# Windowed-attention layers of a decoder: another order of the tail, halved transposes, one more bank, weights in three loads

### What does this kernel compute?

```python
def attn_layer(x, Wqkv, qs, ksc, Wo):            # x (2, 512, 128), 16 heads of 64
    q, k, v = split_heads(x @ Wqkv)
    q = l2norm(q) * qs; k = l2norm(k) * ksc
    q = q * cos * scale + rotate_half(q) * sin * scale
    k = k * cos / scale + rotate_half(k) * sin / scale
    return local_attention(q, k, v) @ Wo         # each query sees the 32 keys before it and itself

def ffn_layer(x, g, bln, W1, b1, W2, b2):
    a, gate = split(layernorm(x) * g + bln @ W1 + b1)     # 341 and 341
    return a * gelu(gate) @ W2 + b2

for i in range(6):
    x = attn_layer(shift_tokens(x), ...) + x
    x = ffn_layer(shift_tokens(x), ...) + x
```

### What does the change do?

The tail puts the q product of the next unit ahead of the values product of pair 6 and its k product behind it, and the output product of pair 6 behind the q and k products of pair 1. The up product of the third chunk goes to bank 2 instead of bank 7. The last piece of V is projected in step 0 instead of step 1. A transpose of 128 x 128 becomes two of 64 rows each, one in each half of the array's rows, with 64 columns of the identity as the moving operand; the lower rows go to bank 4, the upper ones to bank 5, both heads in one bank, and a bank is full only after the last transpose of the pair. The next layer's q, k and V weights come as three loads of their own instead of one, the first after the last V piece has been read, the next two behind the maxima of pairs 3 and 5; the next output weights are asked for behind the last pair of swaps instead of the third.

```diff
@@ -274,20 +274,26 @@
             pe.matmul(ps[:, kv, :], src_of(key, b)[:, 128 * t:128 * t + 128], Wqkv[:, 2, 512 * hf:512 * hf + 512],
                       start=True, stop=True).then_inc(*full[kv].mark((key, b, "v", i)))
 
-        def a_qk_pe(pe, key, b, p):
-            kq, kk = p % 2, 2 + p % 2
+        def a_q_pe(pe, key, b, p):
             if p == 0:
                 src_ready(pe, key, b)
             if p < 2:
-                take(pe, kq)
+                take(pe, p)
             else:
                 pe.wait_ge(*q_part.at((key, b, p - 2, 1)))
-            pe.matmul(ps[:, kq, :], Wqkv[:, 0, 128 * p:128 * p + 128], src_of(key, b), start=True, stop=True).then_inc(*full[kq].mark((key, b, "q", p)))
+            pe.matmul(ps[:, p % 2, :], Wqkv[:, 0, 128 * p:128 * p + 128], src_of(key, b), start=True, stop=True).then_inc(*full[p % 2].mark((key, b, "q", p)))
+
+        def a_k_pe(pe, key, b, p):
+            kk = 2 + p % 2
             if p < 2:
                 take(pe, kk)
             else:
                 pe.wait_ge(*k_part.at((key, b, p - 2, 1)))
             pe.matmul(ps[:, kk, :], Wqkv[:, 1, 128 * p:128 * p + 128], src_of(key, b), start=True, stop=True).then_inc(*full[kk].mark((key, b, "k", p)))
+
+        def a_qk_pe(pe, key, b, p):
+            a_q_pe(pe, key, b, p)
+            a_k_pe(pe, key, b, p)
 
         def a_head_pe(pe, key, b, l2, hooks):
             for p in range(3):
@@ -389,14 +395,19 @@
         def a_turn_pe(pe, key, b, p):
             for h in range(2):
                 pe.wait_ge(*scaled.at((key, b, p, h)))
-                if p == 0:
-                    take(pe, 4 + h)
-                else:
-                    pe.wait_ge(*turned.at((key, b, p - 1, h)))
                 for j in range(4):
                     at0 = 160 * j - (WIN if j % 2 else 0)
-                    last = pe.transpose(ps[:, 4 + h, 128 * j:128 * j + 128], P[:, 2 * (p % 2) + h, at0:at0 + 128], ident[:, :])
-                last.then_inc(*full[4 + h].mark((key, b, "t", p)))
+                    for c_ in range(2):
+                        if h == 0 and j == 0:
+                            if p == 0:
+                                take(pe, 4 + c_)
+                            else:
+                                pe.wait_ge(*turned.at((key, b, p - 1, c_)))
+                        rows = slice(64 * c_, 64 * c_ + 64)
+                        last = pe.transpose(ps[:, 4 + c_, 256 * h + 64 * j:256 * h + 64 * j + 64], P[rows, 2 * (p % 2) + h, at0:at0 + 128],
+                                            ident[rows, rows], tile_position=(64 * c_, 0))
+                        if (h, j) == (1, 3):
+                            last.then_inc(*full[4 + c_].mark((key, b, "t", p)))
 
         def a_values_pe(pe, key, b, p):
             for h in range(2):
@@ -413,7 +424,7 @@
                     vv = V if j % 2 else V2
                     for h in range(2):
                         last = pe.matmul(ps[64 * h:64 * h + 64, 6, 64 * m:64 * m + 64], vv[:, m // 2, 128 * p + 64 * h:128 * p + 64 * h + 64],
-                                         PT[:, 2 * (p % 2) + h, 128 * j + 64 * c_:128 * j + 64 * c_ + 64], start=True, stop=True,
+                                         PT[:, 2 * (p % 2) + c_, 256 * h + 64 * j:256 * h + 64 * j + 64], start=True, stop=True,
                                          tile_position=(0, 64 * h))
             last.then_inc(*full[6].mark((key, b, "o", p)))
 
@@ -434,10 +445,12 @@
                     a_spread_q_pe(pe, key, b, p + 1)
                 if l2 and p == 0:
                     a_spread_k_pe(pe, key, b, 1)
-                if p < 2:
-                    a_v_pe(pe, key, b, NT + 2 + p)
+                if p == 0:
+                    a_v_pe(pe, key, b, 2 * NT - 2)
                 if l2 and p + 2 < NP:
                     a_spread_k_pe(pe, key, b, p + 2)
+                if p == 0:
+                    a_v_pe(pe, key, b, 2 * NT - 1)
                 if p in late:
                     late[p]()
                 if p >= 2:
@@ -448,16 +461,18 @@
                     a_out_pe(pe, key, b, p - 3)
 
         def a_tail_pe(pe, key, b, l2, nxt):
+            if nxt:
+                a_q_pe(pe, *nxt, 0)
             a_values_pe(pe, key, b, NP - 2)
+            if nxt:
+                a_k_pe(pe, *nxt, 0)
             a_out_pe(pe, key, b, NP - 3)
-            if nxt:
-                a_qk_pe(pe, *nxt, 0)
             a_turn_pe(pe, key, b, NP - 1)
-            a_out_pe(pe, key, b, NP - 2)
             if nxt:
                 a_qk_pe(pe, *nxt, 1)
                 if v_with(l2, 1) is not None:
                     a_v_pe(pe, *nxt, v_with(l2, 1))
+            a_out_pe(pe, key, b, NP - 2)
             a_values_pe(pe, key, b, NP - 1)
             if nxt:
                 a_qk_pe(pe, *nxt, 2)
@@ -742,7 +757,7 @@
                     sp.dma_start(swp[e:128:2, i, :], sinp[1 - e:128:2, i, :]).then_inc(swapped[i], 16)
                 if v_with(l2, p) is not None:
                     v2_sp(sp, key, b, v_with(l2, p))
-                if p == 2 and loads:
+                if p == NP - 1 and loads:
                     loads()
             for i in range(3 if l2 else NT, NP):
                 v2_sp(sp, key, b, i)
@@ -760,7 +775,7 @@
                 pe.wait_ge(*normed.at(("A1", b)))
             else:
                 pe.wait_ge(moved, B * key[1] + b + 1)
-                pe.wait_ge(fw_in, 16 * (key[1] + 1))
+                pe.wait_ge(fw_in, 48 * (key[1] + 1))
 
         cols = lambda b: slice(T * b, T * b + T)
 
@@ -2033,6 +2048,8 @@
             take(pe, 7)
             pe.matmul(ps[:, 7, :], mean_m[:, :], fsq, start=True, stop=True).then_inc(*full[7].mark(("F1", l, b, "var")))
 
+        UP = (7, 7, 2)
+
         def f_up_pe(pe, l, b, i):
             c0, m = DIC[i]
             if i == 0:
@@ -2040,8 +2057,8 @@
                 pe.wait_ge(*affine.at(("F", l, b)))
             take(pe, 6)
             pe.matmul(ps[0:m, 6, :], W1[:, DI + c0:DI + c0 + m], fxn, start=True, stop=True).then_inc(*full[6].mark(("F", l, b, "gate", i)))
-            take(pe, 7)
-            pe.matmul(ps[0:m, 7, :], W1[:, c0:c0 + m], fxn, start=True, stop=True).then_inc(*full[7].mark(("F", l, b, "up", i)))
+            take(pe, UP[i])
+            pe.matmul(ps[0:m, UP[i], :], W1[:, c0:c0 + m], fxn, start=True, stop=True).then_inc(*full[UP[i]].mark(("F", l, b, "up", i)))
 
         def f_down_pe(pe, l, b):
             take(pe, Y)
@@ -2174,10 +2191,10 @@
 
         def f_mul_dve(dve, l, b, i):
             m = DIC[i][1]
-            dve.wait_ge(*full[7].at(("F", l, b, "up", i)))
+            dve.wait_ge(*full[UP[i]].at(("F", l, b, "up", i)))
             dve.wait_ge(*gg.at((l, b, i)))
-            dve.scalar_tensor_tensor(fh[0:m, i, :], ps[0:m, 7, :], b1[0:m, i:i + 1], fg[i % 2][0:m, :], ALU.add, ALU.mult).then_inc(*f_mul.mark((l, b, i)))
-            read(dve, 7, f_mul, (l, b, i))
+            dve.scalar_tensor_tensor(fh[0:m, i, :], ps[0:m, UP[i], :], b1[0:m, i:i + 1], fg[i % 2][0:m, :], ALU.add, ALU.mult).then_inc(*f_mul.mark((l, b, i)))
+            read(dve, UP[i], f_mul, (l, b, i))
 
         def f_add_dve(dve, l, b):
             dve.wait_ge(*full[Y].at(("F", l, b, "f2")))
@@ -2230,8 +2247,13 @@
             return A[name][128 * l:128 * l + 128, :]
 
         def f_w_sp(sp, l):
-            sp.dma_start(Wqkv.rearrange("p a b -> p (a b)"), of_layer("F_w", l)).then_inc(fw_in, 16)
+            if l > 0:
+                sp.wait_ge(*v_ready.at((("F", l - 1), B - 1, 2 * NT - 1)))
             sp.dma_start(scl, of_layer("F_scl", l)).then_inc(scl_in, 16)
+            for a in range(3):
+                if l > 0 and a > 0:
+                    sp.wait_ge(*topped.at((("F", l - 1), B - 1, 2 * a + 1, 1)))
+                sp.dma_start(Wqkv[:, a, :], of_layer("F_w", l)[:, INNER * a:INNER * a + INNER]).then_inc(fw_in, 16)
 
         def f_wo_sp(sp, l):
             sp.dma_start(Wo.rearrange("p a b -> p (a b)"), of_layer("F_wo", l)).then_inc(fwo_in, 16)
```

### What did one profiled run look like?

One profiled execution on the slowest core, in us unless ns is written; L12 is line 12 of the kernel. 1 busy time (PEld: TensorE's weight loads), 2 busy tenths in 40 slices (PEclk: granted clock), 3 DMA queues, 4 the chain that ended last, 5 costly groups with the idle time before them and its releaser, 6 DMA issues.

```text
span 1732.9 us, 37924 instructions
## 1 busy us (share of the span) xinstructions
PE 1564.7 (90%) x15445; PEld 857.0 (49%) x15445; DVE 1155.8 (67%) x2006; ACT 928.1 (54%) x1626; POOL 589.0 (34%) x552
## 2 busy tenths in 40 slices
PE   7887659999999998779899999999999999999996
PEld 2645335655555654223536455453635445463543
DVE  6686576666656564336767777776777777677773
ACT  2435333434443444336566667666766766676673
POOL 5462000000000000103655656554564645456461
PEclk9998679999999999879999999999999999999999
DMA  7134100000000000202131413313241331314120
GB/s 252 32 114 200 49 0 7 2 21 2 21 22 1 22 2 1 94 1 87 46 126 68 132 70 100 117 41 123 70 132 58 112 112 47 120 62 144 54 79 13
DMA packets 50666, 119.39 MB, mean 69 GB/s; under 512 B 15296, under 2 KB 20160, under 8 KB 48320
## 3 DMA queue, kind: packets, MB, share of 16 engines
q1 hardware_dynamic: 50496, 116.99, 20.4%
HBM read 37.52 MB, written 0.52 MB: 22 GB/s over the span
## 4 chain that ended last, share of the span: by engine, by line
PE 61%; DVE 19%; ACT 10%; issue 4%; DMA 3%; POOL 2%; SPq 1%; DVEq 0%; ACTq 0%; POOLq 0%
PE ps L415 5%; PE ps L425 5%; PE ps L398 4%; PE ps L1587 3%; PE ps L285 3%; PE ps L290 3%; PE ps L384 3%; PE ps L1640 3%; PE ps L274 3%; DVE nm L658 3%; PE ps L1649 2%; DMA big<-big 2%; ACT big L542 2%; DVE big L610 2%; DVE big L609 2%
## 5 line engine op out<-in xcount | busy, mean ns | idle before, releaser
L709 POOL TENSOR_TENSOR big<-big 128x512 f32<-128x512 f32 x112 | 142.6, 1273 | 307.9 <-DMA big<-big 307.2
L718 POOL TENSOR_TENSOR big<-big,nm 128x384 f32<-128x384 f32 x224 | 185.1, 847 | 164.7 <-DVE nm L651 164.7
L609 DVE TENSOR_TENSOR big<-ps,big 128x512 f32<-128x512 f32 x224 | 153.4, 685 | 85.6 <-ACT sq L487 55.9
L1431 POOL MEMSET big<- 128x512 f32 x1 | 0.5, 525 | 488.8 <-DVE x L1914 488.8
L542 ACT ACTIVATE big<-big 128x384 f32<-128x384 f32 x224 | 109.0, 522 | 92.4 <-DVE big L661 91.7
L610 DVE TENSOR_TENSOR big<-ps,big 128x512 f32<-128x512 f32 x224 | 152.1, 679 | 0.0
L415 PE MATMUL ps<-big 128*64 128x64 f32 x3584 | 129.9, 225 | 22.2 <-ACT big L554 21.4
L415 PEld LDWEIGHTS ps<-big 128*64 128x64 f32 x3584 | 115.7, 138 | 62.5 <-ACT big L554 42.5
L710 POOL TENSOR_TENSOR big<-big 128x512 f32<-128x512 f32 x112 | 144.3, 1288 | 0.0
L1874 DVE TENSOR_TENSOR big<-ps,fix 128x512 f32<-128x512 f32 x192 | 119.1, 682 | 37.2 <-PE ps L1587 36.8
L658 DVE TENSOR_REDUCE nm<-ps 128x4 f32<-128x384 f32 x224 | 112.4, 543 | 39.5 <-PE ps L384 37.5
(11 more groups left out here) (304 smaller groups left out, 2930.9 us busy)
## 6 DMA issues: line engine op xcount, KB each, us to landing
big<-big SPq DMA_DIRECT2D x224, 256.0 KB, 2.4
big<-big SPq DMA_DIRECT2D x112, 128.0 KB, 2.4
big<-in_F_w SPq DMA_DIRECT2D x6, 1536.0 KB, 6.7
big<-in_zero SPq DMA_DIRECT2D x8, 1088.0 KB, 12.6
big<-big SPq DMA_DIRECT2D x84, 64.0 KB, 2.0
big<-in_D_w SPq DMA_DIRECT2D x12, 256.0 KB, 3.1
big<-in_F_wo SPq DMA_DIRECT2D x6, 512.0 KB, 4.3
big<-in_F_w SPq DMA_DIRECT2D x6, 341.0 KB, 3.2
```

Of the source, the lines that this page charges most:

```text
L609: dve.tensor_tensor(tmp[:, i, w, :], ps[:, k, :], tb[:, 2 * w, :], ALU.mult).then_inc(*part.mark((key, b, p, 0)))
L718: pool.tensor_tensor(v, v, nm[:, p % 3, 16 + 4 * h:20 + 4 * h].unsqueeze(2).to_broadcast([128, 4, KW]), ALU.mult)\
```

### What were the times without the change?

| what | before |
|---|---|
| time, median of 3 runs | 1738.53 us (1738.52 to 1744.9) |
| the profiled execution's own time | 1734.79 us |
| its span | 1732.9 us |
| granted TensorE clock, mean over the span | 0.963 |
| busy: TensorE, VectorE, ScalarE, GpSimd | 1564.7, 1155.8, 928.1, 589.0 us |
| stretch 800 to 1730 us (most of the six layers): TensorE busy, granted clock | 874.57 us of 930, 0.99 |
| one later step (from 1384.45 us): VectorE's five kinds of work, L658, L661, L623, L644, L651 | 1.02 + 1.01 + 0.67 + 0.95 + 0.20 us |
| weight loads of the transposes (L398), 128 x 128, duration of one | 142 ns |
| weight loads of L384, 64 x 64, and of L1587, 32 x 128, duration of one | 135 and 187 ns |

### What was expected?

The prediction took TensorE to bound the six layers, with VectorE next. From 1738.5 us it took 18 us for waits (about 10, 3 and 5) and 14 us for transposes, giving about 1706 us, range 1680 to 1734.

### What happened to the run time?

Faster: a run takes 1.5% less time than it did.

The changed kernel takes 1714.88 us (median of 4 runs, 1710.77 to 1718.11); the kernel before takes 1740.78 us beside it. The ratio is 0.985, with a 95% interval of 0.9829 to 0.9871: 25.9 us or 1.5% faster. The profiled executions had spans of 1712.5 and 1732.9 us, 20.4 us apart, so that about 5 us of the 25.9 are not in the traces.

What follows compares the result with a forecast made beforehand.

Steps and rivals of the forecast that it cites:

- Tail order: In the tails, the next q product would run during the values product's 18.0 us of waits for copies, giving about 10 us.
- Last V piece in step 0: The last V piece would fill the 9.2 us that the mask of step 1 waits, giving about 3 us.
- Third up product in its own bank: The third up product waits 5.6 us for its bank; about 5 us of that would come back.
- The loads: The three loads and their new places were to cost nothing, as they land steps ahead of their use.
- Halved transposes: In the six layers' steps, 0.25 us less over some 80 steps, 22 us with unit ends; weighted, some 14 us.
- The doubt: Sixteen transpose loads at 54 ns might take 0.86 us, no gain; at worst 0.4 us more a step, about 1765 us.
- two rates for a half transpose: Half the whole ones' time, 0.4 us less a step, or 54 ns each, 0.86 us for sixteen and no gain.
- VectorE's limit: With faster transposes, VectorE, with 3.85 us of work in a later step, would limit it to about 3.9 or 4.0 us.
- The sum: Whole kernel: 1738.5 us less 18 for the order changes and 14 for the transposes, about 1706 us.

### Why was the prediction right in its range and wrong in its parts?

The main cause of the outcome. TensorE sets the pace of the layers, and the change takes 2.0 us from each of their units. Three parts bring it. The new tail order takes 0.8 us from the stretch between the last mask of a unit and the first of the next (45.8 us before, 44.9 after), 9 us over the eleven. The new places of the loads take another 1.1 to 1.2 us from each of the five stretches ahead of a new layer (47.0 us before), about 6 us. The halved transposes and the V move take 0.66 us from the steps of a unit, 8 us over the twelve; it would be some 5 us more if the granted clock did not fall in step 2 of eight units.

The parts also hang on each other. Taken back alone, the halved transposes cost 22.3 us (1737.2), the loads 12.2 us (1727.1), the tail order 9.9 us (1724.7) and the V move 2.3 us (1717.2), or 24, 13, 12 and 3 us by the ratios to the kernel before on each chip. Together that is more than the gain of 25.9, while the halved transposes put alone on the kernel before gain nothing (1740.9 us). Of the 22.3 us about half is luck. With whole transposes and one added wait, so that GpSimd's adds of swapped halves no longer meet VectorE's two shifted copies, the kernel took 1725.4 us. So 11.8 of the 22.3 us are a collision that whole transposes bring about. The 10.5 us that are left are not the transposes' own time alone, for in most units the granted clock falls to half for 3.4 us. Where it does not fall, the seven distances between a unit's masks sum to 29.3 us with whole transposes and 28.7 with halved ones, 0.6 us more; where it falls, they sum to 30.5 and 29.3 us, 1.2 us more.

- **Tail order, predicted 10 us of the values product's wait.** The q product of the next unit was to fill the wait of the values product for copies out of PSUM. Right. With the old tail the kernel took 1724.7 us, 9.9 us more, that wait was 15.6 us in all instead of 6.8, and last mask to next first mask took 45.7 us instead of 44.9 in nine of eleven units.
- **Last V piece in step 0, predicted 3 us.** It was to fill the wait of step 1's mask for VectorE. The size fits, but is not clear of noise: with it back in step 1 the kernel took 1717.2 us, 2.3 us more. The reason was half seen. The wait of the mask went (9.2 us in all), but the transposes' wait for GpSimd's scaling came (22.9 us in all, 5.1 with the piece back). What was not predicted is that TensorE then idles 1.49 us in step 1, and that its granted clock falls to half for 3.4 us in eight of twelve units, 0.6 us each, some 5 us.
- **Third up product in its own bank, predicted 5 us.** The wait was real (5.6 us in 6 waits) and went as predicted, but that it would give its time back is the step that failed. With only the loads put back as before and the new bank kept, the third up product waited nowhere, yet the second did, 4.7 us in 4 waits, for the old bank, and the stretch ahead of a new layer was mostly 46.1 us against 44.9 elsewhere, as much longer as before the change (47.0 against 45.8). The load of the output weights stood ahead of the swaps, GpSimd got them 1.5 us later, and VectorE was late for everything behind. Five of the six waits in the kernel before follow such a load; one does not, and stays unexplained. What the bank is worth with the new loads was not tried.
- **The loads, predicted to cost nothing and booked with no gain.** This step failed. It asked whether the weights land in time, and not what else waits in that queue. With the loads as before the kernel took 1727.1 us, 12.2 us more. About 6 us of these are the 1.1 to 2.3 us between the masks in four units ahead of a new layer (46.1, 46.1, 46.1 and 47.3 us against 44.9), 3.4 us lie in the steps, and 3.8 us ahead of the layers, where the edit changes next to nothing.
- **Halved transposes, predicted 14 us as a weighted mean, 22 if they gain.** The doubt was rightly placed, but the saving of a step was sized too high: predicted 0.25 us, measured 0.18. That taking the halves back costs 22.3 us, the very 22 of the prediction, is luck, since 11.8 of them are the collision. The prediction had two rates for a half transpose, half the time of the whole ones (26 ns each) and 54 ns (the rate of other loads of 128 columns); the trace shows 40 ns, 0.64 us for sixteen. A later step went from 4.23 to 4.05 us, not to 3.9 or 4.0 by VectorE's limit, since TensorE is still the slower engine there: VectorE idles 0.66 us for its scores ahead of the maxima in that step. The Trainium skill, "TensorE: Matmul & The Clock Gate", section "LDWEIGHTS (loading the stationary operand)", has a load cost its columns over 1.2 in ns whatever the rows, 107 ns for 128 columns. By that figure, as an estimate, sixteen loads one behind another would be 1.7 us; the trace has 0.64 for the sixteen transposes with their loads, so it does not agree with such loads standing in a row.
- **The sum.** It was 1706 us and the time is 1714.9, inside the range. The terms were added as if each would be paid in full. What was booked for the bank (5 us) came from the loads instead (about 6), which is luck, and the transposes' term had neither the collision nor the half clock in it.

On the collision, the records say which way it goes. A copy that starts before GpSimd's add takes 0.42 us, as in the changed kernel, where only the second copy falls under the add:

```profile
1469.78 0.42 DVE L2170 COPY xsh<-x 64x512 f32<-64x512 f32 x1
1469.92 1.41 POOL L724 TENSOR_TENSOR big<-big 128x512 f32<-128x512 f32 x1 [0.90 <-DMA big<-big]
1470.23 1.38 DVE L2171 COPY xsh<-x 64x511 f32<-64x511 f32 x1
```

With whole transposes a copy started 0.12 us after the add (1483.62 and 1483.50) and took 1.43 us, and the second one 1.39. In the changed kernel the one long copy costs nothing between the masks (44.9 us), while two cost about 1 us or more: with whole transposes seven of the eleven stretches have two and take 45.9 to 46.7 us, in the changed kernel one has two, and it is the one of 46.1 us. So a quarter of a microsecond in the arrival of a swap can decide. The Trainium skill, "SBUF — State Buffer", section "Who interferes with whom", says that GpSimd and certain VectorE operations, copies among them, share a pair of ports, and that whoever issues first keeps it for the whole instruction while the other blocks. The trace agrees: 0.42 against 1.4 us, and 0.42 again in each of the eleven stretches between units once the add was made to wait. Whether that wait would also help the changed kernel, in its one stretch of 46.1 us, was not tried.

Open: stops of 0.6 to 1.5 us in the middle of TensorE's work, with nothing that it waits for, were seen with the halved transposes alone, just behind the load of 1.5 MB, and hardly (0.2 us) in the changed kernel with the loads as before. Their cause is not settled. And where halving alone loses between the masks was read from the trace only: two of its units have both copies at 1.3 to 1.4 us, five ahead of a new layer have 47.0 to 48.4 us, as the load of the output weights would give.

### What carries over to other kernels?

A wait names the engine that came last, not what made it late: before giving a late reader's bank to someone else, follow the reader back, here over VectorE and GpSimd to a load queued ahead of small swaps. With another bank for one product the wait can move to the next product in line, so look which of them waits. In a kernel of four busy engines, parts of a change are not to be summed: undo each and also try it alone, since here one part, the halved transposes, was worth 22 us or nothing. Look for short VectorE copies whose durations come in two sizes; in the kernel with whole transposes one added wait on GpSimd won 12 us.

### What did the hardware show that was not expected?

- Half transposes of 64 rows and 128 weight columns, alternating between the two halves of the rows, went at 40 ns each; whole ones of 128 x 128 at 104 ns (0.83 us for eight).
- A VectorE copy of 64 x 512 took 0.42 us alone and 1.43 us behind a GpSimd add that had begun 0.12 us earlier.
- After a stretch with TensorE busy 1.51 of 3.00 us, with one idle time of 1.49 us in it, the granted clock went to 0.5 for 3.4 us in eight of twelve like units and not in the other four.
